# A four-layer graph network: 1563 columns of edges, short last pieces, finer scatter waits, near rows in PSUM

### What is the reference?

```python
h = relu(layernorm(x)); x = x + relu(concat([h, mean over dst of h[src]]) @ W + b)
h = relu(layernorm(x)); x = x + attention(h; 4 heads, softmax over the edges of a dst)   # far rows: k, v of src; near rows: q of dst
h = relu(layernorm(x)); x = x + mlp(concat([sum over dst of mlp_f(edge), sum over src of mlp_b(edge)]))
h = relu(layernorm(x)); x = x + gat(h; 4 heads, softmax over the edges of a src)         # score: leaky_relu(a_src + a_dst + b)
```

### Which lines change?

The order of the edges has ceil(200000/128) = 1563 columns instead of 1568, so that 64 padding places are left; the tables of ranks and histograms keep 1568 columns (NT), of which the last five hold padding and are not scattered. The pieces are 26 of 56 columns and then 40, 36 and 31, 29 in all, and every count of a semaphore is worked out from their widths. GpSimd waits for the messages of a group of four columns instead of a whole piece. In the two softmax passes the scanned near rows and their product with the far rows are written to PSUM instead of back to the loaded SBUF tile; the factors "weight", "mask" and "reset" move to other places of PSUM for that.

```diff
-NC = 1568
+NC = -(-E // P)
+NT = 1568
...
-PC = NC // CW
+WIDTHS = [CW] * 26 + [40, 36, 31]
+PC = len(WIDTHS)
...
         def piece(i):
-            return slice(i * CW, (i + 1) * CW)
+            return slice(sum(WIDTHS[:i]), sum(WIDTHS[:i + 1]))
+
+        def landed(i, ring):
+            return sum(16 * WIDTHS[j] for j in range(i % ring, i + 1, ring))
...
-                self.weight = [psum[2 + u][:, 0:CW * HEADS].rearrange("p (c h) -> p c h", h=HEADS) for u in range(2)]
-                self.mask, self.reset = psum[4][:, 0:CW], psum[5][:, 0:CW]
+                self.weight = [psum[u][:, CW * HEADS:2 * CW * HEADS].rearrange("p (c h) -> p c h", h=HEADS) for u in range(2)]
+                self.mask, self.reset = psum[2][:, 0:CW], psum[2][:, CW:2 * CW]
+                self.near = banks[:, 4:8, :].rearrange("p b w -> p (b w)")[:, 0:CW * NW].rearrange("p (c w) -> p c w", w=NW)
...
                     for f in range(self.NW):
-                        ins = dve.tensor_tensor_scan(nr[:, :, f], mask, nr[:, :, f], 0.0, ALU.mult, ALU.add)
+                        ins = dve.tensor_tensor_scan(nr[:, :, f], mask, loaded[:, :, f], 0.0, ALU.mult, ALU.add)
...
-            def score1(dve, link, nr, got, to):
-                link(dve.tensor_tensor(nr[:, :, :], nr[:, :, :], got[:, :, 0:D], ALU.mult))
-                return dve.tensor_reduce(to[:, :, :], nr[:, :, :].rearrange("p c (h d) -> p c h d", h=HEADS), X, ALU.add)
+            def score1(dve, link, nr, got, product, to):
+                link(dve.tensor_tensor(product, nr, got[:, :, 0:D], ALU.mult))
+                return dve.tensor_reduce(to, product.rearrange("p c (h d) -> p c h d", h=HEADS), X, ALU.add)
...
                         if i >= 1:
-                            pool.wait_ge(s_out2, i * PG)
                             pool.wait_ge(s_ids, i)
-                            for j in range(CW):
-                                at = (i - 1) * CW + j
+                            for j in range(WIDTHS[i - 1]):
+                                at = piece(i - 1).start + j
+                                if j % GC == 0:
+                                    pool.wait_ge(s_out2, group(i - 1) + j // GC + 1)
                                 pool.indirect_dma_start(flow, bass.IndirectOffsetOnAxis(ap=turn[:, at:at + 1], axis=0),
                                                         message[(i - 1) % 2][:, j, :], None).then_inc(s_flow[(i - 1) % 2], 16)
...
-            def score3(dve, link, nr, got, to):
-                link(dve.tensor_tensor(nr[:, :, :], nr[:, :, :], got[:, :, D:D + HEADS], ALU.add))
-                return dve.scalar_tensor_tensor(to[:, :, :], nr[:, :, :], 0.2, nr[:, :, :], ALU.mult, ALU.max)
+            def score3(dve, link, nr, got, both, to):
+                link(dve.tensor_tensor(both, nr, got[:, :, D:D + HEADS], ALU.add))
+                return dve.scalar_tensor_tensor(to, both, 0.2, both, ALU.mult, ALU.max)
```

More of the change, by code:

```diff
@@ L27 @@
 HG = 8
-GR = NC // GC
+GR = NT // GC
 SC = 28
-SL = NC // SC
+SL = NT // SC
 SG = SC // GC
@@ L116, in gnn_kernel @@
         Hs = sb("Hs", [P, NBP, D], F32)
[L117 to L120, removed]
+        near = [sb(f"near{k}", [P, NT], I32) for k in range(2)]
+        far = [sb(f"far{k}", [P, NT], I32) for k in range(2)]
+        keep = [sb(f"keep{k}", [P, NT], BF16) for k in range(2)]
+        turn = sb("turn", [P, NT], I32)
         iof = sb("iof", [P, P], F32)
@@ L193, in width @@
             def width(self, n):
-                return min(P, NC - n * P)
+                return min(P, NT - n * P)
             def pe(self, pe):
@@ L231, in node_tables @@
             link(dve.scalar_tensor_tensor(last[:, :], seed[k][:, :], -1.0, count[k][:, :], ALU.add, ALU.add))
-            link(dve.tensor_scalar(lasti[k][:, :], last[:, :], 0.0, None, ALU.max))
+            link(dve.tensor_scalar(lasti[k][:, :], last[:, :], 0.0, float(ER - 1), ALU.max, ALU.min))
             link(dve.tensor_scalar(first[:, :], seed[k][:, :], dump[:, 0:1], None, ALU.subtract))
@@ L434, in gnn_kernel @@
         with Scope() as c:
-            idso = [sb(f"idso{k}", [P, NC], I32, c) for k in range(2)]
-            low = [sb(f"low{k}", [P, NC], BF16, c) for k in range(2)]
-            high = [sb(f"high{k}", [P, NC], BF16, c) for k in range(2)]
+            idso = [sb(f"idso{k}", [P, NT], I32, c) for k in range(2)]
+            low = [sb(f"low{k}", [P, NT], BF16, c) for k in range(2)]
+            high = [sb(f"high{k}", [P, NT], BF16, c) for k in range(2)]
             hots0 = Hots("rank0", c, low[0], high[0], 4, GC, bank_steps(0))
@@ L552, in gnn_kernel, with columns, put_total @@
             ea_r = edge_attr.bitcast(I32)[EFULL * NC:E, :].unsqueeze(0)
-            ZP = NC // 14
+            ZP = -(-NC // 14)
+            def columns(s):
+                return min(SC, NC - s * SC)
+            def put_total(s):
+                return sum(16 * columns(i) for i in range(s % RECS, s + 1, RECS))
             with nc.Block() as block:
@@ L562, in _ @@
                         if s >= RECS:
[L563 to L566, removed]
+                            sp.wait_ge(s_put[u], put_total(s - RECS))
+                        at, m = slice(s * SC, s * SC + columns(s)), columns(s)
+                        sp.dma_start(slots[u][0:EVEN, 0:m, 2:RW], ea_v[0:EVEN, at, :]).then_inc(s_attr[u], 16)
+                        sp.dma_start(slots[u][EVEN:EFULL, 0:m, 2:RW], ea_v[EVEN:EFULL, at, :]).then_inc(s_attr[u], 16)
                         n = min(SC, max(EPART - s * SC, 0))
@@ L598, in _ @@
                             pool.wait_ge(rank0.pos, g + 1)
-                            for j in range(g % SG * GC, (g % SG + 1) * GC):
+                            for j in range(g % SG * GC, min((g % SG + 1) * GC, columns(s))):
                                 pool.indirect_dma_start(rec, bass.IndirectOffsetOnAxis(ap=place[u][:, j:j + 1], axis=0),
@@ L683, in dve_second @@
                 k, e = self.k, self.edge
-                link(dve.tensor_scalar(self.same[:, :], near[k][:, :], e[:, 0:1], None, ALU.is_equal))
+                link(dve.tensor_scalar(self.same[:, :], near[k][:, 0:NC], e[:, 0:1], None, ALU.is_equal))
                 link(dve.tensor_reduce(self.length[:, :], self.same[:, :], X, ALU.add))
@@ L696, in piece, with in_slot @@
         def piece(i):
-            return slice(i * CW, (i + 1) * CW)
+            return slice(sum(WIDTHS[:i]), sum(WIDTHS[:i + 1]))
+        def landed(i, ring):
+            return sum(16 * WIDTHS[j] for j in range(i % ring, i + 1, ring))
+        def in_slot(u, ring):
+            return len(range(u, PC, ring))
         def by_edge(t, i):
@@ L915, in gnn_kernel @@
             carry = tail[:, 0:D]
[L916 to L920, removed]
+            low = sb("low_b", [P, NT], BF16, c)
+            high = sb("high_b", [P, NT], BF16, c)
+            low32 = sb("low32_b", [P, NT], I32, c)
+            high32 = sb("high32_b", [P, NT], I32, c)
+            lowf = sb("lowf_b", [P, NT], F32, c)
             hots = Hots("rank1", c, low, high, 4, GC, bank_steps(1))
@@ L941, in _ @@
                             sp.wait_ge(s_taken, i - 2)
-                        sp.dma_start(back[i % 3][:, :, :], rec.rearrange("(p c) w -> p c w", c=NC)[:, piece(i), :]).then_inc(s_back[i % 3], 16)
+                        sp.dma_start(back[i % 3][:, 0:WIDTHS[i], :], rec.rearrange("(p c) w -> p c w", c=NC)[:, piece(i), :]).then_inc(s_back[i % 3], 16)
                     turned1.sp(sp)
@@ L962, in _ @@
                             pool.wait_ge(s_kept0[i % 3], i // 3 * 16)
-                        for j in range(CW):
+                        for j in range(WIDTHS[i]):
+                            at = piece(i).start + j
                             pool.indirect_dma_start(got[i % 3][:, j, :], None, table0,
-                                                    bass.IndirectOffsetOnAxis(ap=far[0][:, i * CW + j:i * CW + j + 1], axis=0))\
+                                                    bass.IndirectOffsetOnAxis(ap=far[0][:, at:at + 1], axis=0))\
                                 .then_inc(s_got0[i % 3], 16)
@@ L972, in _ @@
                         dve.wait_ge(s_back[i % 3], (i // 3 + 1) * 16)
-                        dve.tensor_copy(far[0][:, piece(i)].unsqueeze(2), back[i % 3][:, :, 0:1])
-                        dve.tensor_copy(near[0][:, piece(i)].unsqueeze(2), back[i % 3][:, :, 1:2]).then_inc(s_taken, 1)
+                        dve.tensor_copy(far[0][:, piece(i)].unsqueeze(2), back[i % 3][:, 0:WIDTHS[i], 0:1])
+                        dve.tensor_copy(near[0][:, piece(i)].unsqueeze(2), back[i % 3][:, 0:WIDTHS[i], 1:2]).then_inc(s_taken, 1)
+                    dve.memset(far[0][:, NC:NT], PAD)
+                    link(dve.memset(near[0][:, NC:NT], PAD))
                     dve.wait_ge(s_taken, PC)
@@ L983, in _ @@
                     for i in range(PC):
-                        dve.wait_ge(s_got0[i % 3], (i // 3 + 1) * (16 * CW))
+                        w = WIDTHS[i]
```

(114 more changed lines are left out.)

98 lines of the change are left out of this document (51 added, 47 removed).

### What does the profiler show before the change?

The page is one execution under the profiler, slowest core; times in us unless marked ns, Lnnn a source line. Parts: engine busy times, 40 slices in busy tenths (PEclk is TensorE's granted clock), DMA queues, the critical chain, the costliest instruction groups (busy, mean ns, idle before and its releaser), DMA issues. The chain is left out here.

```text
span 13405.4 us, 94250 instructions
## 1 busy us (share of the span) xinstructions
PE 5140.7 (38%) x26901; PEld 3464.6 (26%) x26901; DVE 5114.0 (38%) x16881; ACT 2301.6 (17%) x6620; POOL 9729.5 (73%) x10218
## 2 busy tenths in 40 slices
PE   7766662466665000000044544655646511000002
PEld 5555552244443000000022323333323310000002
DVE  9866763466665232332301010010000052445543
ACT  1433331244442000000011111111111100000000
POOL 1777777777777777777677777777777767777775
PEclk6877776677876555555555555555555555555555
DMA  1222222122211122222111111111111151222222
GB/s 39 64 51 56 51 56 80 44 58 58 58 55 43 44 53 54 56 57 51 36 32 33 28 34 27 28 34 28 29 33 28 23 172 28 72 74 75 63 75 66
DMA packets 900941, 685.61 MB, mean 51 GB/s; under 512 B 672652, under 2 KB 830476, under 8 KB 889676
## 3 DMA queue, kind: packets, MB, share of 16 engines
q1 hardware_dynamic: 570780, 487.64, 12.0%
q0 software_dynamic: 326560, 191.43, 8.8%
q10 hardware_dynamic: 3088, 0.51, 0.0%
HBM read 373.74 MB, written 305.14 MB: 51 GB/s over the span
## 5 line engine op out<-in xcount | busy, mean ns | idle before, releaser
L600 POOL DMA_INDIRECT rec<-slot,place x1568 | 1510.9, 964 | 491.1 <-issue 473.5
L1385 POOL DMA_INDIRECT flow<-message,turn x1568 | 1502.7, 958 | 500.5 <-issue 478.1
L1054 POOL DMA_INDIRECT l1got<-table,far x1568 | 1498.2, 956 | 500.9 <-issue 500.9
L964 POOL DMA_INDIRECT got<-table,far x1568 | 1488.5, 949 | 496.2 <-issue 477.6
L1054 POOL DMA_INDIRECT l3got<-table,far x1568 | 1481.0, 945 | 499.9 <-issue 499.9
L1377 POOL DMA_INDIRECT comb<-table,far x1568 | 1480.6, 944 | 477.9 <-issue 477.9
L1150 PE MATMUL banks<-fix_diag,ones 128*128 128x512 f32 x4 | 4.2, 1142 | 4263.4 <-DVE fix_diag L1174 4263.4
L1410 DVE COPY message<-far 128x56 int32<-128x56 int32 x28 | 7.1, 255 | 3129.3 <-DMA flow<-message,turn 3129.2
L1456 PE MATMUL banks<-ident,comb 128*80 128x128 f32 x1568 | 404.1, 416 | 1840.7 <-DMA comb<-table,far 1840.7
L1150 PEld LDWEIGHTS banks<-fix_diag,ones 128*128 128x128 f32 x4 | 1.0, 310 | 4264.7 <-DVE fix_diag L1174 4264.7
L1456 PEld LDWEIGHTS banks<-ident,comb 128*80 128x80 f32 x1568 | 296.5, 207 | 1897.1 <-issue 1863.6
(11 more groups left out here) (319 smaller groups left out, 13296.9 us busy)
## 6 DMA issues: line engine op xcount, KB each, us to landing
sums<-l3out SPq DMA_DIRECT2D x28, 3808.0 KB, 11.4
rank0row<-lows SPq DMA_DIRECT2D x56, 896.0 KB
rank1row<-lows SPq DMA_DIRECT2D x56, 896.0 KB
sums<-l1out SPq DMA_DIRECT2D x28, 1120.0 KB, 4.5
spread<-zeros SPq DMA_DIRECT2D x126, 224.0 KB
came<-flow SPq DMA_DIRECT2D x14, 1904.0 KB, 12.0
rec<-slot,place POOLq DMA_INDIRECT x1568
got<-table,far POOLq DMA_INDIRECT x1568
```

What stands on the lines that cost most here:

```text
L600: pool.indirect_dma_start(rec, bass.IndirectOffsetOnAxis(ap=place[u][:, j:j + 1], axis=0), slots[u][:, j, :], None).then_inc(s_put[u], 16)
L964: pool.indirect_dma_start(got[i % 3][:, j, :], None, table0, bass.IndirectOffsetOnAxis(ap=far[0][:, i * CW + j:i * CW + j + 1], axis=0))\
L1054: pool.indirect_dma_start(self.gots[i % 2][:, j, :], None, self.table, bass.IndirectOffsetOnAxis(ap=far[self.k][:, i * CW + j:i * CW + j + ...
L1385: pool.indirect_dma_start(flow, bass.IndirectOffsetOnAxis(ap=turn[:, at:at + 1], axis=0), message[(i - 1) % 2][:, j, :], None).then_inc(s_ ...
```

### How long did it take before?

| | |
|---|---|
| time, median of 3 | 13396.0 us (13378.67 to 13407.12) |
| time of the profiled execution | 13407.23 us |
| span of the profiled execution | 13405.4 us |
| GpSimd (POOL) busy | 9729.5 us, 73%, 10218 instructions |
| VectorE (DVE) busy | 5114.0 us, 38% |
| TensorE (PE) busy | 5140.7 us, 38% |
| ScalarE (ACT) busy | 2301.6 us, 17% |
| DMA | 685.61 MB, mean 51 GB/s |

### Faster or slower?

The edit saved 0.72% of the run time.

The changed kernel takes 13299.16 us, the median of 4 executions (13298.86 to 13300.6), beside 13399.31 us of the kernel before (13378.67 to 13407.12): ratio 0.9928, 95% interval 0.9911 to 0.9945. It is about 100 us faster, inside the forecast range and 24 us above its middle. The profiled executions differ by 107.9 us (spans of 13405.4 and 13297.5 us); the profiled one of before was among its slowest.

The account below looks back on a forecast made before the run. The prediction took GpSimd, issuing one indirect DMA per column in six passes, to bound the kernel. Its terms, 37 + 40 + 20 + 24 = 121 us, gave 13275 us, range 13240 to 13315.

Parts of the forecast that it names:

- Columns: All six GpSimd passes: five fewer columns in each, 30 issues of about 1.25 us, 37 us gained.
- Short last pieces: Ends of passes, 31 columns for 56: about 15 us after layer 3, 6 in l1, 3 in first pass, 24 in all.
- Near rows in PSUM: Softmax passes: one product operand in PSUM ends the delay of GpSimd issues, 30 us in l1 and 10 us in l3.
- Scatter waits: L1385 message scatters: waits by group and a short last piece remove about 20 of 22.3 us waited for ScalarE.
- Memory at odd places: Softmax and message passes: 1563-column rows and 29th piece cost 5 us per piece, 435 us, about 13710 us; slower 0.03.

### Why was the prediction right in direction and range, and 24 us too low?

The main cause of the gain is that GpSimd, which issues one indirect DMA per column and waits for little, has fewer columns to issue and is held up less, at the ends of passes above all. Four parts were undone or done alone, and their sizes add up: 43.8 us for 1563 columns with a last piece of 51, 24.4 us for the short last pieces, 19.3 us for the near rows in PSUM and 4.3 us in the median for the finer scatter wait, 91.8 us. Between the medians of before and after lie 100.2 us as measured together (13399.31 and 13299.16), and 94.9 us from the later 13394.03. The largest part are the columns: alone they took the kernel from 13394.03 to 13350.27 us. The prediction summed the same four parts to 121 us. It was too high by 21 us for the near rows and 16 us for the scatter waits, and too low by about 7 us for the columns and the last pieces together.

- **Columns.** Forecast 37 us from 30 issues at 1.25 us. Done alone they gave 43.8 us, of which about 4 us came from a last piece of 51 columns instead of 56, so some 39 us. The step held.
- **Short last pieces.** Forecast 24 us: 15 at the end of layer 3, 6 after layer 1, 3 after the first pass. GpSimd's idle time at the four ends fell from 100.3 to 73.8 us, 26.5 us: 14.7 in layer 3, 5.9 in layer 1, 2.5 in layer 0, and 3.4 in layer 2, which the forecast left out; with a last piece of 51 put back the kernel took 24.4 us more. The step held: the scans shrank by a third, as forecast (21.82 to 15.12 us for 132 of them).
- **Near rows in PSUM.** Forecast 40 us; with them put back in SBUF the kernel took 19.3 us more, 16 us of it in the two softmax passes of its trace. This is the term that was mis-sized most. The prediction took the 41 and 22 us by which the two softmax passes exceeded layer 2's gathers, and put most of it down to the products of two SBUF tiles. Their excess has two parts. In layer 1 some 19 us is busy time, issues held to 1.1 to 1.8 us, two of them to 2.8 us, and that went: the mean fell from 956 to 944 ns. The other 22 to 23 us, in each pass, is 13 gaps of 2 us, 112 issues apart, each ahead of the second issue of every other piece. They are the same before and after, and layer 3, whose product takes 0.39 us, has them too, so it had almost nothing to win: the forecast 10 us there were about 1. The forecast also left the delay under the two subtractions of SBUF tiles that follow the product in place; most of it went as well, by luck of timing, since the issues now fell ahead of them or near their ends (about 0.99 us where it was 1.09 to 1.10). In layer 1, on the pieces with a gap, most of the product ran in the gap and hurt less (1.13 us). The chain of reasoning compared totals of busy and idle time; the idle time, all of it put down to "issue", stood 22 to 23 us apart already in the rows of before.
- **Scatter waits.** Forecast 20 us, from the 22.3 us that the trace of before showed, 11.58 us at the first piece and 10.76 us at the last. In the trace after both are gone, the first of them helped by a grant of 0.75 in that stretch. But the wait for a whole piece put back alone cost only 4.3 us in the median of four executions, which is less than the 5.3 us between the two medians of the kernel before, and 18 us in the slowest, which is the one whose trace shows 14.0 us of waiting. This term was mis-sized too: one trace of before, among its slowest executions, made the waits look certain. In the traces they go with TensorE's clock: at a grant of 0.50 (1.2 GHz) a piece took it 81 us, longer than the 70 us of GpSimd's issues, and with a grant of 0.74 in the mean it took 43 us for a last piece of 51 columns, and GpSimd did not wait. That fits the later ten executions of the kernel before, which fall into two groups about 10 us apart, seven at 13391.95 to 13394.29 us and three at 13402.56 to 13404.08 us. Whether the clock spared the faster executions is argued and not shown: they left only a mean grant, which does not order them, and of the six traces only one has a higher grant at the first piece and one at the last.
- **Memory at odd places.** The strongest way to a slower time, rows of 1563 columns that would hold up loads and stores, did not appear: with the columns alone the passes of the records, of layer 1 and of layer 3 were 6.4 to 8.3 us shorter from the first issue to the last, and that of layer 0 7.8 us, where five issues are 6.2.

Of the near rows, the Trainium skill says in "SBUF — State Buffer", section "Who interferes with whom", that a VectorE instruction with two SBUF inputs contends with a GpSimd instruction that reads SBUF, and one with at most one SBUF input, outside the 2-port modes, does not. The traces agree: 1.65 us under the product with both inputs in SBUF, 0.94 us with one of them in PSUM.

### What carries over to other kernels?

Where one engine issues work at a fixed step and everything else hides behind it, count its issues first, then what stands after the last one of each pass, and make the last pieces short. Before an excess is put down to a cause, split it into longer instructions and gaps between them, and see whether the gaps come at places where the suspect isn't running or is short. A wait that one trace shows is worth its size only in the executions that have it, so look at the spread of the times before counting it in full. Here the wait by group kept GpSimd from waiting even where TensorE ran at the lower clock.

### What was not expected of the hardware?

An indirect issue that begins while VectorE works on two SBUF inputs is held until that instruction ends and then takes 0.81 us more. So it was with all 54 stretched issues of the layer 1 pass, both in the kernel before and with the near rows put back in SBUF (0.81 to 0.82 us). In the latter it reads: 4568.98 + 1.65 = 4570.63 us is 0.81 us after the end of the product (4567.79 + 2.03 = 4569.82), and a subtraction of 0.38 us, begun 0.10 us before the issue, made it 1.09 us. An issue begun 0.06 us ahead of the product was not held at all, and in these two traces three that began within 0.02 us of its start took 0.94 us too. So a long product holds up one issue, not all that fall into it, and at most by what is left of it. Two SBUF inputs are not the only case: in layer 0's pass of the kernel before, 52 of the 57 issues above 0.97 us began under a VectorE comparison of one SBUF tile with one value per partition (L314), and ended 0.81 to 0.82 us after it.

The 13 gaps of about 2 us in each softmax pass stand in the kernel before and after alike; two of them, from the timelines of before (layer 1) and of after (layer 3):

```profile
4939.36 1.13 POOL L1054 DMA_INDIRECT l1got<-table,far  x1 [2.08 <-issue]
```

```profile
11271.22 0.39 DVE L1636 TENSOR_TENSOR l3near<-banks,l3got 128x224 f32<-128x224 f32 x1 [34.30 <-DMA l3got<-table,far]
...
11272.92 0.94 POOL L1077 DMA_INDIRECT l3got<-table,far  x1 [2.00 <-issue]
```

They cost 22 to 23 us per pass and are missing in the other gathers; their cause was not tried and stays open.

The spread of the execution times went with the scatter waits: kernels that wait for a whole piece spread over 12 us and more (before: 13378.67 to 13407.12 and, later, 13391.95 to 13404.08; then 13344.19 to 13356.43 and 13300.76 to 13317.35), and those that wait by group over 1.7 to 3.4 us (13298.86 to 13300.6, 13315.91 to 13319.28, 13321.93 to 13325.24). These are three to ten executions of each, and the 28 us of the first range are more than the 22.3 us of both waits, so the waits are not its only cause.
